# Four stacked graph layers: masks move to GpSimd, a bias is transferred, roots and a doubled state move to ScalarE, and all engines get a new order

## The edit

The subtraction of the second layer's third graph goes from GpSimd to TensorE. Six masks (`edges0` of graphs 2 and 3, `pads` of all) go from VectorE to GpSimd. The message bias is brought by two transfers instead of a TensorE product and two copies. `twice_x3` goes to ScalarE, for which GpSimd makes one more product. The last graph's square roots in layers 2 and 3 that VectorE uses are made by ScalarE, with the reciprocals on VectorE. The weights are split in other pieces with a signal for each, and every engine has a new order and new banks; of the orders only the ends are shown, and that of GpSimd whole.

```diff
@@ -31,10 +31,10 @@
 SUBTRACT = [["pe", "pe", "pe", "pool"],
-            ["pe", "pool", "pool", "pool"]]
-PIECES = [(0, 4), (4, 7), (7, 10), (10, 13)]
+            ["pe", "pool", "pe", "pool"]]
+PIECES = [(0, 3), (3, 6), (6, 9), (9, 13)]
@@ -97,6 +97,7 @@
         ones_rows = sb("ones_rows", [P, P], F32R)
         brel = sb("brel_parts", [P, NT * P], F32R)
         mhalf = sb("mhalf", [P, 2 * NT])
+        root_bias = sb("root_bias", [P, 3])
         b_ext = sb("b_ext", [P, MS])
         bn_v, bn_r, bn_s, bn_ms, bn_b = (sb(n, [P, 2]) for n in ("bn_v", "bn_r", "bn_s", "bn_ms", "bn_b"))
@@ -193,6 +194,10 @@
             return sum(w == who for w in SUBTRACT[a][:g + 1])
+        def dve_turn(a, hp, g):
+            return PAIR * (turns("dve", a, g) + (a and turns("dve", 0, B - 1))) - 1 + hp
         CHUNKS = [(0, 0), (1, 0), (0, 1), (1, 1)]
@@ -229,6 +234,11 @@
             load_x0(2)
             load_x0(3)
             sp.dma_start(w_raw[:], consts[:, SPLIT:WIDTH]).then_inc(sem("late_consts"), 16)
+            bmsg, bse = OFFSET["bmsg"][0], OFFSET["bse"][0]
+            sp.dma_start(b_ext[:, 0:P], consts[:, bmsg:bmsg + P]).then_inc(sem("b_ext_loaded"), 16)
+            sp.dma_start(b_ext[:, P:MS], consts[0:SE, bse:bse + 1].rearrange("s o -> o s").broadcast_to([P, SE]),
+                         allow_slow_non_contiguous=True)\
+                .then_inc(sem("b_ext_loaded"), 16)
             for g in range(B):
                 load_adjT(g)
@@ -300,8 +310,10 @@
                 if who == "pe":
                     pe.wait_ge(sem(f"l{a}_leaky_p{hp}"), g + 1)
                     pe.wait_ge(sem(f"l{a}_floor"), g + 1)
+                elif who == "dve":
+                    pe.wait_ge(sem("dve_shift"), dve_turn(a, hp, g))
                 else:
-                    pe.wait_ge(sem(f"l{a}_{who}_shift_p{hp}"), turns(who, a, g))
+                    pe.wait_ge(sem(f"l{a}_pool_shift_p{hp}"), turns(who, a, g))
                 dst = claim(name, f"turned{a}{k}", f"l{a}_exp_c{k}", g)
                 for h in range(PAIR):
@@ -367,14 +379,6 @@
                                    start=True, stop=True)
                 mm.then_inc(sem("l2_msg_full"), 1)
-            def place_bias(name):
-                pe.wait_ge(sem("ident_loaded"), 16)
-                pe.wait_ge(sem("consts"), 16)
-                dst = claim(name, "place_bias", "b_ext", 0)
-                pe.matmul(dst[:, 0:SE], c("bse")[0:SE, :].broadcast_to([SE, P]), ident[0:SE, 0:SE], start=True, stop=True)\
-                    .then_inc(sem("place_bias"), 1)
             def turn_factors(g, name):
@@ -459,7 +463,7 @@
             def state_new(g, name):
                 if g == 0:
-                    pe.wait_ge(sem("w_lo"), 1)
+                    pe.wait_ge(sem("w_lo"), len(PIECES))
                 pe.wait_ge(sem("l2_x_lo"), g + 1)
                 dst = claim(name, "state", "l2_gh", g)[:, 0:N]
...
-            convolve_root(1); back2(3, name="D", t=1); convolve3(0); turn_h(2, name="B"); convolve3(1)
-            bias_rel(2, name="F"); relate(2, name="B"); turn_h(3, name="C", t=0); convolve_root(2); convolve3(2)
-            turn_h(3, name="H", t=1); bias_rel(3, name="A"); convolve_root(3, t=0); relate(3, name="C", t=0)
-            relate(3, name="B", t=1); convolve_root(3, t=1); convolve3(3, t=0); convolve3(3, t=1)
...
+            back2(3, name="G", t=1); convolve3(0); turn_h(2, name="B"); convolve3(1); bias_rel(2, name="F")
+            turn_h(3, name="H", t=0); relate(2, name="B"); convolve_root(2); bias_rel(3, name="C")
+            relate(3, name="H", t=0); turn_h(3, name="E", t=1); convolve3(2); convolve_root(3, t=0)
+            relate(3, name="A", t=1); convolve_root(3, t=1); convolve3(3, t=0); convolve3(3, t=1)
@@ -708,6 +712,28 @@
                 act.activation(tz[g], place["update", g, None][:, 0:N], ACT.Tanh, bias=brzh[:, 1:2], scale=0.5)\
                     .then_inc(sem("l2_tz"), 1)
+            def preload():
+                act.activation(root_bias[:, 2:3], root_bias[:, 1:2], ACT.Sqrt)
+            def deviation(k, t):
+                g, at = B - 1, 8 * NT + NT * (k == 2) + t
+                act.wait_ge(sem(f"l{k}_stats"), count(g, t))
+                act.activation(stat[k][g][:, at:at + 1], stat[k][g][:, 6 * NT + 2 * t + 1:6 * NT + 2 * t + 2], ACT.Sqrt,
+                               bias=root_bias[:, 3 - k:4 - k], scale=1.0 + EPS if k == 2 else 1.0)\
+                    .then_inc(sem("last_dev"), 1)
+            def twice_x3(g, t=None):
+                act.wait_ge(sem("l3_hn"), count(g, t))
+                act.wait_ge(sem("l2_bias"), count(g, t))
+                one = stat[2][g]
+                for i in tiles_of(t):
+                    last = act.activation(x2x[g][:, i, :], tiles(place["y2", g, t])[:, i, :], ACT.Identity,
+                                          bias=one[:, i:i + 1], scale=one[:, 10 * NT + i:10 * NT + i + 1])
+                last.then_inc(sem("l2_x"), 1)
             def new_tanh(g, t=None):
                 act.wait_ge(sem("l2_pn"), count(g, t))
                 part = tr[g][:, columns_of(t)]
...
-            new_tanh(3, t=1); copy_gW(0); copy_gW(1); affine_h(2); copy_gW(2); affine_h(3, t=0); affine_h(3, t=1)
-            copy_gW(3, t=0); copy_gW(3, t=1); norm3(0); norm3(1); norm3(2)
...
+            update_tanh(3); affine_h(1); copy_gW(0); preload(); deviation(2, t=0); copy_gW(1); deviation(2, t=1)
+            affine_h(2); twice_x3(2); affine_h(3, t=0); copy_gW(2); twice_x3(3, t=0); copy_gW(3, t=0)
+            affine_h(3, t=1); twice_x3(3, t=1); copy_gW(3, t=1); norm3(0); norm3(1); deviation(3, t=0); norm3(2)
+            deviation(3, t=1)
@@ -781,12 +809,11 @@
                 for at in range(k0 * step, k1 * step, step):
                     last = gp.tensor_tensor(w_lo[:, at:at + step], w_raw[:, at:at + step],
                                             w_hi[:, at:at + step].bitcast(F32), ALU.subtract)
-                if k1 * step == WIDTH - SPLIT:
-                    last.then_inc(sem("w_lo"), 1)
+                last.then_inc(sem("w_lo"), 1)
             def sum_weights():
-                gp.wait_ge(sem("w_lo"), 1)
+                gp.wait_ge(sem("w_lo"), 3)
                 for j in range(0, FOLDS, 2):
                     last = gp.tensor_tensor(sums[:, j:j + 2, :], folds[:, j:j + 2, 0, :], sums[:, j:j + 2, :], ALU.add)
                 last.then_inc(sem("w_sum"), 1)
@@ -808,6 +835,20 @@
                 for r, side in enumerate("lr"):
                     last = gp.tensor_tensor(wa[:, r, :], w_ext[1][:, 0:P], c(f"a1{side}"), ALU.mult)
                 last.then_inc(sem("wa1"), 1)
+            def edges0(g):
+                gp.wait_ge(sem(f"adj_loaded_{g}"), 16)
+                gp.tensor_scalar(edge0[g][:], adj_sb[g][:], 0.0, NEG, ALU.is_le, ALU.mult).then_inc(sem("l0_pool_edge"), 1)
+            def pads(g):
+                if g == 0:
+                    for t in range(NT):
+                        gp.wait_ge(sem(f"adj_loaded_0_t{t}"), 16)
+                else:
+                    gp.wait_ge(sem(f"adj_loaded_{g}"), 16)
+                gp.tensor_scalar(pad[g][:], adj_sb[g][:], EPS, NEG, ALU.is_le, ALU.mult).then_inc(sem("l1_pad"), 1)
             def set_up():
@@ -836,26 +877,33 @@
             def root(k, g, t=None):
                 one = stat[k][g]
-                kinds = 2 if k == 2 else 1
                 ts, n = tiles_slice(t), len(tiles_of(t))
                 mean_var = one[:, 6 * NT:8 * NT].rearrange("p (t two) -> p t two", t=NT)
                 mean, raw = mean_var[:, ts, 0], mean_var[:, ts, 1]
-                once, twice = one[:, 8 * NT:9 * NT][:, ts], one[:, 9 * NT:10 * NT][:, ts]
-                var, rstd = (one[:, at * NT:(at + kinds) * NT].rearrange("p (k t) -> p k t", k=kinds)[:, :, ts]
-                             for at in (8, 10))
+                spare, minus, var, var2, rstd, rstd2 = (one[:, at * NT:(at + 1) * NT][:, ts] for at in (0, 1, 8, 9, 10, 11))
+                half = mhalf[:, 0:n]
                 gp.wait_ge(sem(f"l{k}_stats"), count(g, t))
+                if k == 2 and t is not None:
+                    gp.tensor_scalar(minus, mean, -1.0, 0.0, ALU.mult, ALU.add)
+                    link(gp.tensor_scalar(var, raw, 0.25, EPS, ALU.mult, ALU.add))
+                    link(gp.tensor_tensor(rstd, var, half, ALU.pow))
+                    gp.tensor_tensor(spare, minus, rstd, ALU.mult).then_inc(sem("l2_bias"), 1)
+                    return
                 if k == 2:
-                    gp.tensor_scalar(twice, raw, 1.0 + EPS, 4.0 * EPS * EPS, ALU.mult, ALU.add)
-                    link(gp.tensor_scalar(once, raw, 0.25, EPS, ALU.mult, ALU.add))
-                else:
-                    if k == 3 and t is None:
-                        gp.tensor_scalar(twice, mean, -1.0, 0.0, ALU.mult, ALU.add)
-                    link(gp.tensor_scalar(once, raw, 1.0, EPS, ALU.mult, ALU.add))
```

(109 more changed lines are left out.)

117 lines of the change are left out of this document (44 added, 73 removed).

## What the kernel has to compute

```python
x = layernorm(x + gat0(x, adj, W, a))      # 4 heads; softmax over leaky(e_i + e_j), NEG where adj <= 0
x = layernorm(x + gat1(x, adj, ...))       # adds adj * we; NEG where adj <= 1e-5; leaky at the end
x = layernorm(x + gru(x, conv_and_messages(x)))
    # conv1d of 17 taps with batch norm; msg = relu(x @ w_msg.T + b_msg);
    # s = x @ w_se.T + b_se; A = exp(-|s_i - s_j|^2) * ones; x_nmp = A @ msg; three gates
h = layernorm(x, gamma, beta)              # layer 3
x = layernorm(x + relu((adj @ h) @ W_rel + b_rel + h @ W_root))
# layernorm(x) = (x - mean) / sqrt(var + 1e-5)
```

## The kernel as it stood

| what | value |
|---|---|
| time, median of 3 runs | 130.11 us (129.74 to 130.16) |
| time of the profiled execution, and its span | 130.3 us, 128.2 us on core 6 |
| spans of the eight cores | 126.1 to 128.2 us |
| busy: TensorE, VectorE, ScalarE, GpSimd | 115.0, 100.3, 81.4, 70.0 us |
| GpSimd idle until the constants are there, before `set_up` | 11.1 us |
| `pads` of one graph on VectorE, start to start of the next operation | 11.64 to 11.98 us |
| last statistics of VectorE, start and length | 124.28 us, 0.18 us |

### Profiler output for the unedited kernel

One profiled execution on the slowest core, in us unless ns is written; L12 is line 12 of the kernel. 1 busy time (PEld: TensorE's weight loads), 2 busy tenths in 40 slices (PEclk: granted clock), 3 DMA queues, 4 the chain that ended last, 5 costly groups with the idle time before them and its releaser, 6 DMA issues.

```text
span 128.2 us, 3116 instructions; the slowest of 8 cores (126.1 to 128.2 us)
## 1 busy us (share of the span) xinstructions
PE 115.0 (90%) x1026; PEld 100.7 (79%) x1026; DVE 100.3 (78%) x374; ACT 81.4 (64%) x193; POOL 70.0 (55%) x169
## 2 busy tenths in 40 slices
PE   6988999998599999797699879999999999999930
PEld 6967987968359696656396779999999999999920
DVE  0279999999796977999979895758279797699972
ACT  4009999998269999779877715557356103963480
POOL 7000440099998889999999955350300270027782
PEclk9999999999869999999999999999999999999997
DMA  3999970302030000300000000000000000000022
GB/s 83 170 319 309 339 257 21 82 5 84 0 82 0 5 5 5 82 0 0 0 0 5 0 0 5 0 3 3 0 5 0 0 0 0 0 5 0 0 84 82
DMA packets 3903, 6.54 MB, mean 51 GB/s; under 512 B 432, under 2 KB 2736, under 8 KB 3760
## 3 DMA queue, kind: packets, MB, share of 16 engines
q1 hardware_dynamic: 3456, 6.02, 15.8%
q10 hardware_dynamic: 432, 0.33, 1.2%
HBM read 5.83 MB, written 0.52 MB: 50 GB/s over the span
## 4 chain that ended last, share of the span: by engine, by line
PE 54%; DVE 18%; POOL 18%; issue 6%; ACT 1%; POOLq 1%; DVEq 0%
POOL area L832 6%; DVE area L1023 6%; POOL stat L854 4%; PE bank_H L544 4%; PE bank_F L328 3%; POOL sum_lo L800 2%; DVE stat L969 2%; POOL stat L853 2%; PE bank_C L444 2%; PE bank_F L444 2%; PE bank_F L436 2%; PE bank_C L436 2%; PE bank_F L435 2%; DVE area L978 2%; PE bank_C L435 2%
## 5 line engine op out<-in xcount | busy, mean ns | idle before, releaser
L608 ACT ACTIVATE area<-area,he 128x256 f32<-128x256 f32 x64 | 27.1, 502 | 0.2
L832 POOL TENSOR_SCALAR area<-area,small 128x256 f32<-128x256 f32 x32 | 16.2, 520 | 1.0 <-DVE small L1040 0.9
L854 POOL TENSOR_TENSOR stat<-stat,mhalf 128x2 f32<-128x2 f32 (+2 forms) x18 | 13.5, 750 | 1.5
L848 POOL TENSOR_SCALAR stat<-stat 128x2 f32<-128x2 f32 (+1 forms) x5 | 1.4, 284 | 19.8 <-DVE stat L972 19.7
L782 POOL TENSOR_TENSOR w_lo<-w_raw,w_hi 128x256 fp32r<-128x256 f32 x13 | 10.3, 821 | 0.0
L853 POOL TENSOR_SCALAR stat<-stat 128x2 f32<-128x2 f32 (+1 forms) x13 | 3.4, 260 | 9.5 <-DVE stat L972 8.6
L817 POOL TENSOR_TENSOR brz<-cst 128x2 f32<-128x2 f32 x1 | 0.2, 198 | 11.1 <-DMA cst<-in_consts 11.1
L544 PE MATMUL bank_H<-ones 128*128 128x128 f32 x20 | 4.6, 429 | 1.0 <-DVE ones L1207 1.0
L1123 DVE TENSOR_TENSOR area<-area,adjT 128x512 f32<-128x512 f32 x4 | 2.8, 707 | 3.1 <-ACT area L684 3.1
L310 PE MATMUL bank_G<-cst,area 128*128 128x128 f32 x24 | 5.0, 278 | 0.2 <-issue 0.2
L1023 DVE DVE_READ_ACCUMULATOR2_ANT small<- 128x1 f32 x64 | 5.2, 81 | 0.0
(11 more groups left out here) (544 smaller groups left out, 453.2 us busy)
## 6 DMA issues: line engine op xcount, KB each, us to landing
w_raw<-in_consts SPq DMA_DIRECT2D x1, 1664.0 KB, 12.0
adjT<-in_adjT SPq DMA_DIRECT2D x4, 256.0 KB, 2.6
adj<-in_adj SPq DMA_DIRECT2D x3, 256.0 KB, 6.2
cst<-in_consts SPq DMA_DIRECT2D x1, 633.0 KB, 8.1
x<-in_x SPq DMA_DIRECT2D x4, 128.0 KB, 8.0
xT<-in_xT SPq DMA_DIRECT2D x3, 128.0 KB, 6.0
out<-area SPq DMA_DIRECT2D x3, 128.0 KB, 1.7
adj<-in_adj SPq DMA_DIRECT2D x2, 128.0 KB, 5.2
```

The lines of the kernel that those rows point to most:

```text
L608: last = act.activation(low[g][:, hp, t, h, :], sc[g][:, hp, t, h, :], ACT.Prelu, bias=he[g][:, t, at:at + 1], alpha=SLOPE)
L832: last = gp.tensor_scalar(low[g][:, hp, t, h, :], low[g][:, hp, t, h, :], 1.0, small[a][g][:, 2, at:at + 1], ALU.mult, ALU.add)
L854: last = gp.tensor_tensor(rstd, var, mhalf[:, 0:kinds * n].rearrange("p (k t) -> p k t", k=kinds), ALU.pow)
```

## Forecast, written ahead of the run

It took TensorE to bound the full stretch from 76 to about 112 us, with a limit shared by GpSimd, TensorE and VectorE ahead of it. 130.1 less 1.2 (earlier start) and 0.8 (tail) gave 128.1 us, range 126.5 to 129.9 us.

## Measured

| | before | after |
|---|---|---|
| time, median | 130.13 us (129.74 to 130.29, 4 runs) | 124.93 us (124.82 to 125.14, 4 runs) |
| profiled execution | 130.3 us | 124.82 us |
| spans of the cores | 126.1 to 128.2 us | 121.3 to 122.7 us |

What follows compares the result with a forecast made beforehand.

Steps and rivals of the forecast that it cites:

- The long stretch in which TensorE is full only shifts with its start: From 76 to about 112 us TensorE is full and loses no matrix work, so those 36 us only shift.
- The start of the full stretch comes 1.2 us earlier: Ahead of 76 us, where the limit is shared: 1.2 us gained, clearly less than GpSimd's relief.
- GpSimd's relief of about 4.3 us: Second attention layer: one graph's shift leaves GpSimd, where a set of eight costs about 4.3 us.
- TensorE pays 1.8 us for 16 products more: Ahead of the full stretch: the moved shift gives TensorE 16 small products at 0.11 us, so 1.8 us.
- The rival in which they land where TensorE is the limit: New products, GpSimd's masks delaying VectorE and ScalarE's doubled state delaying the tail give 131.0 us; slower by over 0.3%: 0.13.
- The masks free VectorE of 2 us or so and fall into GpSimd's wait for the constants: Before 40 us: six masks and bias copies free VectorE of about 2.4 us, filling GpSimd's 11 us wait.
- The tail gives 0.8 us, by a root on ScalarE: At the end: ScalarE root and VectorE reciprocal need about 0.6 instead of 1.4 us; 0.8 us taken with doubled state.
- as feared: Tail: the 0.6 us held unless ScalarE still had the third graph's output in hand.
- The sum: Whole kernel: 130.1 - 1.2 - 0.8 = 128.1 us.

## Review

### Why the prediction missed the size

The main cause of the 5.2 us is that GpSimd's queue no longer holds up TensorE in the two attention layers. It was tried from both sides. In the changed kernel, with only the second layer's third graph subtracted by GpSimd again instead of TensorE (the folding of the weights moved behind it in GpSimd's list), the time was 129.89 us, ratio 1.0003 to the kernel before: the whole gain was gone. On the kernel before, that move together with a new order of GpSimd's list gave 128.03 us, ratio 0.9857, so 1.9 us. The first number is too high for the share of the move, as the other engines' orders were fitted to it; the second needs none of them. So this queue is shown to be worth about 1.9 us by itself, and without the move nothing is left of the gain.

In what follows an aggregation is the product in which an attention layer sums each node's neighbours, one per graph, and the folded weights are those with which the convolution begins.

- **The long stretch in which TensorE is full only shifts with its start.** Right: from the first convolution product to the last gate product the kernels took 40.9 and 40.5 us.
- **The start of the full stretch comes 1.2 us earlier.** This step failed. The first convolution product came 4.6 us earlier (71.7 to 67.1 us, medians of the cores). The reasoning was that GpSimd's relief of about 4.3 us would mostly be eaten, since TensorE and VectorE are nearly full too. (4.3 us is the length of the last set of shifts; the set that was moved took 3.9 us in the kernel before.) But TensorE's gaps of 2.5 us between 41 and 62 us and of 1.2 us up to 76 us closed, to 0.4 and 0.2 us, and with the shift put back on GpSimd they opened again: TensorE waited 3.21 us in one place, and the last aggregation came 5.6 us later. About 4.5 us of that is GpSimd's longer queue, and about 1 us is TensorE's granted clock, which fell on seven of the eight cores (0.79 around the wait on one of them). So the gaps were waits for GpSimd, and its relief wasn't eaten.
- **Nothing was counted between 29 and 41 us.** There the kernel before let TensorE wait 1.91 us for a shift that stood behind 3.99 us of weight split on GpSimd, and on five of the eight cores the aggregation after it ran slowly (3.45 us on the slowest core instead of 1.9 us, with a granted clock of 0.86 over the stretch). Between the first layer's second and fourth aggregations the change gained 3.4 us. But it is no separate term to be added: with only the two shifts put ahead of the split the kernel before took 129.67 us, 0.5 us less, because the split then held up the next inverse square root by 2.6 us. With all of GpSimd's list in the new order and the subtraction moved, 2.8 us were kept up to the second layer's first aggregation, which stands ahead of the moved work: up to there the order counts. Behind it the amount of work counts too: with the shift put back on GpSimd the changed kernel was still 3.2 us ahead of the kernel before at the second layer's third aggregation, and 1.5 us behind it at the fourth.
- **TensorE pays 1.8 us for 16 products more.** The price is right (they step by 0.11 us), but they went into time that TensorE had been waiting. The rival in which they land where TensorE is the limit, for 131.0 us, didn't come; how that number was added up wasn't said.
- **The masks free VectorE of 2 us or so and fall into GpSimd's wait for the constants.** Right in sign: with the masks back on VectorE the changed kernel took 126.30 us, 1.25 us more by the ratios. But they cost GpSimd far more than VectorE, 1.9 us or more each against 0.34 us, and only three of the six ran ahead of the constants. The others ran from 18.15 to 24.35 us on the slowest core, just ahead of GpSimd's first root, and VectorE waited 0.87 us there for one of them.
- **The tail gives 0.8 us, by a root on ScalarE.** The size came by luck: 0.7 us were found from the last gate product to the end, but the reason holds for less than half of it. From VectorE's last statistics to its last normalisation 1.4 us were to become 0.6 us and became 1.1 us, as ScalarE was held, as feared, by the third graph's output; that is 0.3 us. The other 0.4 us come ahead of TensorE's last product, from the new orders, banks and doubled state together, which weren't tried apart. With the old tail in the new order and banks the kernel took 128.18 us, but 1.49 us of its loss of 3.2 us is TensorE's wait for a bank that VectorE emptied late, and its root on GpSimd took 1.13 us where ScalarE's took 1.09 us.
- **The sum.** 1.2 and 0.8 us were forecast; 4.6, 0.5 and 0.7 us of span were found, so the time fell below the range. The direction was right, and the term for the start of the full stretch was mis-sized by a factor of nearly four.

What the single undone parts cost (0.5, 1.25, 3.2 and 5.2 us by the ratios) adds up to more than the gain, since orders and banks were fitted to all of them together. The kernel before with the shift moved and GpSimd's new order still started the convolution 2.0 us later than the changed kernel (69.1 against 67.1 us); how these divide between the masks, the other engines' new orders and the new banks stays open.

### What to carry to other kernels

When several engines look nearly full, ask whose results end the gaps of the others: that one's work can count in full, and here cost more where TensorE's clock fell behind the wait as well. Test it by moving one piece of work off that engine, and once more by moving it back. Putting an urgent item ahead of a bulk item in an engine's queue only helps if the bulk item's next follower can bear it, so check the item behind. A wait shown as "issue" ahead of a TensorE product that needs another engine's result is read from that engine's own timeline.

### What the runs showed of the hardware

A switch to the square root costs ScalarE one table load. Timeline of ScalarE in the changed kernel, core 6:

```profile
109.79 0.38 ACT L751 ACTIVATE area<-bank_A 128x256 f32<-128x256 f32 x1
110.19 1.28 ACT L717 ACT_TABLE_LOAD   x1
111.48 0.20 ACT L717 ACTIVATE root_bias<-root_bias 128x1 f32<-128x1 f32 x1
111.61 0.29 ACT L723 ACTIVATE stat<-stat,root_bias 128x1 f32<-128x1 f32 x1
...
114.58 0.48 ACT L733 ACTIVATE area<-bank_A,stat 128x128 f32<-128x128 f32 x1
```

The load took 1.28 us, and the first activation behind it followed at once. The Trainium skill, "ScalarE: Activation LUTs", section "What ACT_TABLE_LOAD costs", gives about 1283 ns for the load and about 1380 ns more for a drain. The trace agrees on the load; it shows no such drain, neither ahead of the load (the copy before it ended at 110.17 us) nor behind it. Put at 110.19 us it fell into a wait that ScalarE had anyway.

A mask costs GpSimd 1.92 us (128x512), where in the kernel before VectorE's next operation started 0.34 us after its own. The timelines of GpSimd and VectorE in the changed kernel, core 6, show a second price, which hangs on what GpSimd does at the time:

```profile
10.63 1.92 POOL L842 TENSOR_SCALAR edge<-adj 128x512 f32<-128x512 f32 x1 [1.52 <-DMA adj<-in_adj]
12.85 1.92 POOL L842 TENSOR_SCALAR edge<-adj 128x512 f32<-128x512 f32 x1 [0.29 <-DMA adj<-in_adj]
...
10.65 0.61 DVE L1085 SCALAR_TENSOR_TENSOR small<-small 128x8 f32<-128x8 f32 x1
...
14.23 0.17 DVE L1085 SCALAR_TENSOR_TENSOR small<-small 128x8 f32<-128x8 f32 x1
...
34.95 2.10 POOL L810 TENSOR_TENSOR w_lo<-w_raw,w_hi 128x256 fp32r<-128x256 f32 x3
...
36.43 0.65 DVE L1085 SCALAR_TENSOR_TENSOR small<-small 128x8 f32<-128x8 f32 x1
```

The VectorE operation of line 1085 has eight elements and both inputs in SBUF, the on-chip memory. Over all eight cores it took 0.17 us in the 12 cases in which GpSimd stood still, 0.65 or 0.66 us in all 24 cases beside the weight split (line 810, two input tensors), and 0.17 us in 25 of 27 cases beside a mask (lines 842 and 851, one input tensor); the two others took 0.57 and 0.61 us. The Trainium skill, "GPSIMD Engine Reference", section "1. Specifications", lists the SBUF interfaces as shared with VectorE, with contention for VectorE operations of two SBUF inputs. The 0.65 us agree with that, and the 0.17 us beside the masks show that not every such meeting costs; why the masks mostly don't is not shown.

Cores of one execution answered the same wait with different clocks. In the kernel before TensorE waited 1.9 us near 31 us on all eight cores; between 29 and 41 us the granted clock was then 0.86 on five of them, with a stretch at 1.2 GHz, and 1.00 on three.
